# Output projection in 14 tiles of 128 tokens, and a spare list made by TensorE

### What is the reference?

```python
# attention: out is [8, 224, 1024], then
return out @ Wo + bo + _lora(out, o_down, o_up, o_alpha)
...
x = x + _L0_xattn_ref(_layernorm(x, axis=-1), ctx_768, ...)
# feed-forward on xf = layernorm(x) in [1792, 512]
scores = jax.nn.softmax(xf @ w_gate, axis=-1)
weights, idx = jax.lax.top_k(scores, TOP_K)          # TOP_K = 2 of 8
oh = jax.nn.one_hot(flat_e, N_EXP, dtype=jnp.int32)
pos = (jnp.cumsum(oh, axis=0) * oh).sum(-1) - 1      # place in the expert's list
exp_x = exp_x.at[flat_e, pos_c].add(xf[tok] * vmask)
h = jnp.einsum('ecd,edf->ecf', exp_x, c_fc)
a, g = jnp.split(h, 2, axis=-1)
h = jax.nn.silu(a) * g
exp_out = jnp.einsum('ecf,efd->ecd', h, c_proj)
...
x = x + _L0_ffn_ref(_layernorm(x, axis=-1), w_gate, c_fc, c_proj)
```

### What does the change do?

The projection takes the tokens in 14 tiles of 128, without regard to the batches, in 7 groups of two. The 24 indirect DMAs for the spare entries are gone. In their place VectorE computes for each of the first 256 tokens and each expert the slot that the token would fill (zero if it is routed there), compares that with the numbers 1 to 128 into a one-hot matrix, TensorE multiplies a matrix of the token numbers with it in 16 matmuls that add up in one PSUM tile of 8 x 128, VectorE copies the result into an 8 x 128 list, and GpSimd writes this list by one DMA and waits for it to land before the first routed list. The projection's first load of attention output takes 256 tokens, from the first two batches. The pieces of the first expert's weights are split at other groups. The scratch list loses the dump area behind its slots.

```diff
-SPARE = 3
-assert SPARE * TQ >= 2 * STEP - 1
+SPARE = 2
+assert SPARE * P >= 2 * STEP - 1
 assert TOKENS == KMAX * STEP
 OC = ID // P
 XNS = 6
+TILES, GROUPS = TOKENS // P, TOKENS // (2 * P)
...
+def o_rows(dram, g):
+
+    return dram["oT"].rearrange("(c p) b n -> p c (b n)", p=P)[:, :, g * QT * P:(g + 1) * QT * P]
...
+W0_PIECES = {2: (0,), 3: (1, 2), 4: (3,), 5: (4, 5)}
...
+        number = sb("token_number", [P, SPARE, E, E], F32R)
+        slots_r, slots_i = view["slots"][:, 0], view["slots"][:, 1].bitcast(I32)
+        shift = sb("spare_shift", [P, SPARE, E])
+        spare_at = sb("spare_at", [P, SPARE, E])
+        spare_hot = w2[:, 0, 0:SPARE * E * STEP // D].rearrange("p c d -> p (c d)").rearrange("p (t e n) -> p t e n", t=SPARE, e=E)
+        spare_list = sb("spare_list", [E, STEP, 2])
...
-            def write_list(no, entry):
-                return nc.gpsimd.indirect_dma_start(out=dram["tokens"], out_offset=bass.IndirectOffsetOnAxis(ap=no, axis=0),
-                                                    in_=entry, in_offset=None)
-
-            def list_spare(g):
-
-                pool.wait_ge(spare_ready, g + 1)
-                for T in groups[g]:
-                    if T < SPARE:
-                        for e in range(E):
-                            write_list(spare_no[:, T, e:e + 1], spare_token[:, T]).then_inc(spared, 16)
+            def list_spares():
+
+                pool.wait_ge(blanked, 16)
+                pool.wait_ge(spare_ready, 1)
+                pool.dma_start(dram["tokens"].rearrange("(e k p) c -> e k (p c)", e=E, p=STEP)[:, 0],
+                               spare_list[:].rearrange("e p c -> e (p c)")).then_inc(spared, 16)
+                pool.wait_ge(spared, 16)
...
-            for b in range(B):
-                if b + 1 < B:
+            for b in range(GROUPS):
+                if b + 1 < GROUPS:
                     add_bias(b + 1)
-                if b == 2:
-                    pool.wait_ge(blanked, 16)
-                    list_spare(0)
                 if b == 3:
-                    list_spare(1)
-                    pool.wait_ge(spared, 16 * SPARE * E)
+                    list_spares()
                     list_routed(0)
                 if b >= 3:
                     list_routed(b - 2)
-            for g in range(B - 2, len(groups)):
+            for g in range(GROUPS - 2, len(groups)):
                 list_routed(g)
...
-                if t0 < SPARE:
-                    unrouted(g, t0, min(n, SPARE - t0))
-
-            def unrouted(g, t0, n):
-
-                of = slice(t0, t0 + n)
-                nc.vector.tensor_tensor(spare_at[:, 0:n], slot[:, 0:n], to_spare[:, of], ALU.add)
-                step(nc.vector.tensor_tensor(spare[:, 0:n], slot[:, 0:n], least[:, of], ALU.is_ge))
-                step(nc.vector.scalar_tensor_tensor(out=spare[:, 0:n], in0=both[:, g % 2, 0:n], scalar=1.0, in1=spare[:, 0:n],
+                if g == 0:
+                    unrouted()
+
+            def unrouted():
+
+                step(nc.vector.tensor_tensor(spare_at[:], slot[:], shift[:], ALU.add))
+                step(nc.vector.scalar_tensor_tensor(out=spare_at[:], in0=both[:, 0], scalar=1.0, in1=spare_at[:],
                                                     op0=ALU.is_lt, op1=ALU.mult))
-                step(nc.vector.tensor_tensor(spare[:, 0:n], spare[:, 0:n], spare_at[:, 0:n], ALU.mult))
-                nc.vector.tensor_tensor(spare_no[:, of], spare[:, 0:n], beyond[:, of], ALU.add).then_inc(spare_ready, 1)
+                for T in range(SPARE):
+                    nc.vector.tensor_tensor(spare_hot[:, T], slots_r.rearrange("p (o n) -> p o n", o=1).to_broadcast((P, E, STEP)),
+                                            spare_at[:, T].rearrange("p (e o) -> p e o", o=1).to_broadcast((P, E, STEP)),
+                                            ALU.is_equal).then_inc(spare_chosen, 1)
+
+            def spares():
+                dve.wait_ge(spare_found, 1)
+                nc.vector.tensor_copy(spare_list[:, :, 0].bitcast(I32), ps_u[:]).then_inc(spare_ready, 1)
...
                 norm(b)
-                if b >= 2:
-                    weights_low(b - 2)
-            choose(B - 3)
-            residual(NT - 2)
-            norm(B - 1)
-            place(B - 3)
-            weights_low(B - 3)
-            residual(NT - 1)
-            norm(B)
-            choose(B - 2)
-            choose(B - 1)
-            place(B - 2)
-            choose(B)
-            place(B - 1)
-            place(B)
+                for c in W0_PIECES.get(b, ()):
+                    weights_low(c)
+                if b == 3:
+                    spares()
+            choose(GROUPS - 3)
+            residual(TILES - 2)
+            norm(GROUPS - 1)
+            place(GROUPS - 3)
+            residual(TILES - 1)
...
+            def find_spares():
+
+                pe.wait_ge(spare_chosen, SPARE)
+                for n, (T, e) in enumerate((T, e) for T in range(SPARE) for e in range(E)):
+                    mm = nc.tensor.matmul(ps_u[:], number[:, T, e], spare_hot[:, T, e], start=(n == 0), stop=(n == SPARE * E - 1))
+                mm.then_inc(spare_found, 1)
...
+            for b in range(GROUPS):
                 multiply(b * QT)
+                if b == 3:
+                    find_spares()
                 if b >= 2:
                     rank(b - 2)
                 if b >= 1:
                     turn(b - 1)
...
-                            sp.wait_ge(out_stored[i], 16 * PAIRS // 2 + 16)
+                            sp.wait_ge(out_stored[i], 16 * 2 * PAIRS // 2 + 16)
...
```

More of the change, by code:

```diff
@@ L386, in late_views @@
     at = lambda lo, n: w[:, lo:lo + n]
-    words, n = OC * N, OC * RANK
-    return {"o_l": [at(2 * i * words, words).rearrange("p (c n) -> p c n", n=N) for i in range(2)],
-            "o_h": [at((2 * i + 1) * words, words).rearrange("p (c n) -> p c n", n=N) for i in range(2)],
+    words, n = OC * QT * P, OC * RANK
+    return {"o_l": [at(2 * i * words, words).rearrange("p (c n) -> p c n", n=QT * P) for i in range(2)],
+            "o_h": [at((2 * i + 1) * words, words).rearrange("p (c n) -> p c n", n=QT * P) for i in range(2)],
             "wo_h": at(KV_AT, OC * D).rearrange("p (c d) -> p c d", d=D),
@@ L397, in late_views @@
             "seen": rows[:, 5 * n + D:5 * n + D + OC],
[L398 to L404, removed]
+            "slots": rows[:, 2 * QT * D:2 * QT * D + 2 * STEP].rearrange("p (i n) -> p i n", i=2),
+            "xn": rows[:, 0:2 * QT * D].rearrange("p (t d) -> p t d", d=D),
+            "xnT": const["x_flat"][:, 0:QT * XC * P].rearrange("p (t c n) -> p t c n", t=QT, c=XC)}
+def o_rows(dram, g):
+    return dram["oT"].rearrange("(c p) b n -> p c (b n)", p=P)[:, :, g * QT * P:(g + 1) * QT * P]
 PIECE = 2 * F
 FC_PIECES, PIECES = XC, XC + FC * D // PIECE
+W0_PIECES = {2: (0,), 3: (1, 2), 4: (3,), 5: (4, 5)}
 def expert_weights(dram, stage, e):
@@ L433, in weight_piece, with list_tokens @@
     return w2[:, part, h:h + FC // 2].rearrange("p c d -> p (c d)")
+def list_tokens(nc, dram, no, entry):
+    return nc.gpsimd.indirect_dma_start(out=dram["tokens"], out_offset=bass.IndirectOffsetOnAxis(ap=no, axis=0), in_=entry, in_offset=None)
 def project(nc, dram, const):
@@ L450, in sem @@
             return ctx.enter_context(nc.semaphore(name))
-        xr = [sb(f"x_ring{i}", [TQ, QT, D])[:] for i in range(XRS)]
-        more_xn = sb("more_xn", [TQ, 2, D])
+        xr = [sb(f"x_ring{i}", [P, QT, D])[:] for i in range(XRS)]
+        more_xn = sb("more_xn", [P, 2, D])
         xn = [xn[:, i] for i in range(4)] + [more_xn[:, i] for i in range(2)]
-        bo = sb("bo_sb", [TQ, D])[:]
+        bo = sb("bo_sb", [P, D])[:]
         wg = sb("w_gate_sb", [P, XC, E])
-        eps = sb("eps2", [TQ, 1])
@@ L458, in project @@
[L458 to L469, removed]
-        blank = sb("blank_list", [E * KMAX, STEP, 2])
@@ L471, in project @@
[L471 to L485, removed]
+        eps = sb("eps2", [P, 1])
+        bn = sb("bn2", [P, XNS, 6])
+        mv = sb("mv2", [P, XNS, 2])
+        std = sb("std2", [P, XNS])
+        rstd = sb("rstd2", [P, XNS])
+        ones = sb("ones_r", [P, P])
+        tri = sb("tri", [P, P])
+        iota = sb("iota_e", [P, E])
@@ new lines, in project @@
+        logits = sb("logits", [P, TILES, E])
+        top = sb("top", [P, TILES, 8])
+        ids = sb("ids", [P, TILES], I32)
+        token = sb("token", [P, TILES, 2, 2])
+        place_no = sb("place_no", [P, TILES, 2], U32)
+        blank = sb("blank_list", [E * KMAX, STEP, 2])
+        order = sb("token_order", [P, SPARE])
+        number = sb("token_number", [P, SPARE, E, E], F32R)
+        slots_r, slots_i = view["slots"][:, 0], view["slots"][:, 1].bitcast(I32)
+        shift = sb("spare_shift", [P, SPARE, E])
@@ L486, in project @@
+        spare_at = sb("spare_at", [P, SPARE, E])
```

(151 more changed lines are left out.)

4 lines of the change are left out of this document (2 added, 2 removed).

### What did one profiled run look like?

How to read it: one execution, slowest core, us unless ns; L and a number is a source line. 1 busy time by engine, 2 the same in 40 slices (tenths; PEclk the granted TensorE clock), 3 DMA queues, 4 the chain that set the end, 5 groups by cost and what they waited for, 6 DMA issues and landing times. The chain is left out here.

```text
span 1756.7 us, 29937 instructions
## 1 busy us (share of the span) xinstructions
PE 1647.9 (94%) x11237; PEld 1463.8 (83%) x11238; DVE 1059.6 (60%) x2366; ACT 869.7 (50%) x1885; POOL 461.9 (26%) x714
## 2 busy tenths in 40 slices
PE   6899999999999999999999999796759999999997
PEld 3899999999999999999999999575648778888885
DVE  6677777777777777777777767663734434234321
ACT  5465566566566566566566566443323423233321
POOL 4122222222222222222222222336621222222111
PEclk9899999999999999999999999899869999999999
DMA  7010010010010010010010001376235554253422
GB/s 248 1 47 9 7 46 9 7 46 10 7 46 9 7 46 10 7 46 9 7 46 10 7 17 58 113 228 127 74 126 145 146 142 127 58 144 90 95 40 38
DMA packets 68540, 107.73 MB, mean 61 GB/s; under 512 B 18673, under 2 KB 41201, under 8 KB 68385
## 3 DMA queue, kind: packets, MB, share of 16 engines
q1 hardware_dynamic: 50496, 59.96, 12.4%
q0 software_dynamic: 9376, 17.41, 5.7%
q10 hardware_dynamic: 8544, 28.71, 4.6%
HBM read 82.55 MB, written 23.50 MB: 60 GB/s over the span
## 5 line engine op out<-in xcount | busy, mean ns | idle before, releaser
L1761 PE MATMUL ps_h<-w,x_rowsT 128*128 128x512 f32 x1152 | 279.6, 400 | 2.5 <-DVE x_rowsT L1708 1.4
L1297 DVE TENSOR_TENSOR pT_l<-ps_ring,pT_h 125x448 fp32r<-125x448 f32 x384 | 237.8, 620 | 63.4 <-ACT pT_h L1183 62.7
L1761 PEld LDWEIGHTS ps_h<-w,x_rowsT 128*128 128x128 f32 x1152 | 215.5, 189 | 53.9 <-DVE x_rowsT L1708 1.8
L1132 POOL TENSOR_TENSOR prob<-ipa_exp,rsum 112x8 f32<-112x8 f32 x128 | 25.8, 202 | 799.6 <-DVE rsum L1330 799.6
L1441 PE MATMUL ps_ring<-ident,prob 112*125 112x112 f32 x1536 | 228.7, 272 | 1.2 <-DVE pT_l L1297 1.0
L1136 POOL TENSOR_SCALAR prob<-prob,rsum 112x746 f32<-112x746 f32 x256 | 227.4, 901 | 0.0
L1215 ACT ACTIVATE prob<-ps_s,nmax 112x746 f32<-112x746 f32 x256 | 226.0, 885 | 0.0
L1441 PEld LDWEIGHTS ps_ring<-ident,prob 112*125 112x125 f32 x1536 | 208.0, 189 | 5.0 <-DVE pT_l L1297 1.8
L1183 ACT CAST pT_h<-ps_ring 125x448 fp32r<-125x448 f32 x384 | 206.9, 539 | 9.3 <-PE ps_ring L1441 0.8
L1419 PE MATMUL ps_ring<-ctxT_h,weights 128*128 128x376 f32 x768 | 206.2, 350 | 1.4 <-DVE ctxT_l L1279 1.4
L1459 PE MATMUL ps_ring<-pT_h,V 125*128 125x224 f32 x768 | 181.1, 281 | 17.6 <-DVE pT_l L1297 16.5
(11 more groups left out here) (214 smaller groups left out, 3107.8 us busy)
## 6 DMA issues: line engine op xcount, KB each, us to landing
stage<-in_L_ffn_c_fc ACTq DMA_DIRECT2D x6, 2304.0 KB, 8.5
stage<-in_L_ffn_c_proj ACTq DMA_DIRECT2D x6, 1536.0 KB, 9.7
oT_scratch<-oT SPq DMA_DIRECT2D x64, 112.0 KB, 2.3
weights<-oT_scratch SPq DMA_DIRECT2D x8, 896.0 KB, 8.3
stage<-in_L_ffn_c_fc SPq DMA_DIRECT2D x2, 3072.0 KB, 13.6
ctx_flat<-in_ctx SPq DMA_DIRECT2D x16, 375.0 KB
stage<-in_L_ffn_c_fc ACTq DMA_DIRECT2D x6, 768.0 KB, 5.5
x_flat<-in_x SPq DMA_DIRECT2D x8, 448.0 KB, 12.9
```

Of the source, the lines that this page charges most:

```text
L1297: last = nc.vector.tensor_tensor(pT[1][at], ps[0:KC, 0:4 * TQ].rearrange("p (c n) -> p c n", c=4), pT[0][at].bitcast(F32), ALU.subtract)
L1761: mm = nc.tensor.matmul(ps_h[:, j], xT[:, a, c], W1[buf][:, m, c, j * 512:(j + 1) * 512], start=(n == 0), stop=(n == 3 * XC - 1))
```

### How fast was the old version?

| what | value |
| --- | --- |
| time, median of 3 runs | 1759.65 us (1756.23 to 1763.89) |
| the profiled execution | 1758.52 us, span 1756.7 us, mean granted clock 0.971 |
| TensorE matmuls busy | 1647.9 us, 94% of the span |
| TensorE weight loads busy | 1463.8 us, 83% |
| VectorE busy | 1059.6 us, 60% |
| ScalarE busy | 869.7 us, 50% |
| GpSimd busy | 461.9 us, 26% |
| output projection, first matmul of it to the feed-forward's first transpose | 1128.81 to 1294.88 us |

### What was predicted before the run?

TensorE was taken to set the projection's pace while fed. Gains of 13.8, 17.1 and 3.3 us, together 34, less about 2 and 1 to 3 us of costs, gave net about 31 us: 1728 us, range 1714 to 1744.

### Did it help?

The kernel now needs 1.7% less time.

The changed kernel takes 1729.99 us (median of 4, 1727.56 to 1731.26), the kernel before 1757.94 us in the same comparison. The ratio is 0.9833, 95% interval 0.9811 to 0.9855: 28 us, 1.7%, faster.

What follows compares the result with a forecast made beforehand.

Steps and rivals of the forecast that it cites:

- Two tiles fewer take one group of 13.8 us out: Output projection on TensorE: a 128-token tile costs what a 112-token one does, so one two-tile group goes: 13.8 us.
- The hole came from GpSimd's queue: Before 1234.82 TensorE waits 17.12 us: 24 spare lists, their landing and eight routed lists delay GpSimd's bias add, making VectorE late.
- The change replaces the 24 by one transfer, and so the hole closes: In the projection, one small transfer puts the bias ahead of VectorE again and removes TensorE's hole: 17.1 us.
- The two slow tiles behind the hole give back 3.3 us: TensorE's two projection tiles after the hole take 7.51 and 7.38 us instead of 5.8; 3.3 us more is regained.
- The list costs 2 us on TensorE, and 1 to 3 us where VectorE's and ScalarE's larger work is exposed: Projection costs: 16 small matmuls about 2 us; comparisons, list copy and operands one seventh larger another 1 to 3 us.
- The end of the stage and the feed-forward keep their lengths: The projection's serial end (rank, place, eight lists, table) keeps its length; the feed-forward part is the same work.
- The route to a slower kernel: Projection queues stand still for the list; the 17 us hole stays, a like one opens: about 1770 us; slower given 0.02.

### Why was the prediction right, and which terms were off?

The forecast was 1728 us, faster, within 1714 to 1744; measured were 1729.99 us. The main cause of the 28 us: the projection lost one of its eight groups of two tiles, about 14 us, and a hole of 17.12 us in TensorE's work. The hole had come from 24 indirect DMAs for the spare entries, which kept GpSimd from adding a later tile's bias. With these DMAs alone left out of the kernel before, the stage from the first projection matmul to the feed-forward fell from 166.1 to 143.5 us and the time to 1733.87 us; with the changed kernel it fell to 137.0 us.

Point by point:

- Two tiles fewer take one group of 13.8 us out, and a tile of 128 tokens costs no more than one of 112. Right. 24 matmuls for a tile took 5.75 us with 128 tokens and 5.8 with 112, and a group took 14.0 us from start to start with either where TensorE did not wait. Two kernels without any spare list, with 16 and with 14 tiles, differ by 13.4 us in the stage; they differ in the order of the weight pieces too, and the one with 14 tiles has two waits of about 1.5 us that the other has not.
- The hole came from GpSimd's queue, where 24 spare DMAs and their landing stood ahead of a bias add. Right, shown by leaving these DMAs out: the hole vanished, with the routed lists still ahead of that add and the load of x as before.
- The change replaces the 24 by one transfer, and so the hole closes. It closed, but the step gave the one transfer credit that it shares with the tile count. With 14 tiles and the spare entries still written by indirect DMA, 16 of them, the stage was 141.0 us and the time 1735.26 us: the hole was already gone. Leaving the lists' DMAs out takes 22.6 us off the stage (to 143.5), the 14 tiles with indirect DMAs take 25.1 us off (to 141.0), and the whole change 29.1, because both shorten the same hole. The list by TensorE with 16 tiles was not run.
- The two slow tiles behind the hole give back 3.3 us. This term was too large: 1.7 us. Before, the tiles took 7.51 and 7.38 us, with a mean granted clock of 0.74 to 0.77 over each. The first, behind the 17.12 us in which TensorE stood idle, ran at 0.50, the level of 1.2 GHz, until about 1238.5 and then at full speed, 2.4 GHz. The second fell to 0.50 again, behind a wait of 1.56 us. After, one tile still took 7.31 us, at a mean of 0.76, behind a wait of 2.61 us; a tile at full clock took 5.75.
- The list costs 2 us on TensorE, and 1 to 3 us where VectorE's and ScalarE's larger work is exposed. The 16 matmuls moved the next work by 1.0 us, half of the term. The larger cost is one that this step did not have. With the whole list path left out the stage was 6.9 us shorter, 130.0 us, and 5.0 us of that lie ahead of the last tile. GpSimd waits 9.99 us for VectorE to copy the list, so its eight routed lists end at 1211.1, and the bias add behind them falls on VectorE's routing. There an operation on two numbers took 3.01 us, TensorE waited 2.61 us and ran the next tile at the lower clock. With that bias add cut to 8 of 512 columns the operation took 0.41 us, the wait was gone, the tile took 5.74, and the stage was 2.7 us shorter.
- The end of the stage and the feed-forward keep their lengths. Right. The feed-forward took 461.8 us before and 462.1 after. The end of the stage, from the last tile's start, took 34.4 and 33.9 us.

The sum again with measured terms: 14.0 for the group, 17.1 for the hole, 1.7 for slow tiles, against 1.0 for the list's matmuls and 2.6 for longer waits for the routing (1.41, 2.61 and 1.36 us after, 1.27 and 1.56 around the hole before). That is 29.2 us up to the last tile's start, where 28.6 were measured (131.6 to 103.1); the end of the stage adds 0.5. The forecast's own terms, 34.2 less 3 to 5, come to 29 to 31, and it took the upper end, 31. Its slow-tile term was 1.6 too large, and its costs, 3 to 5 us, were near the 3.6 measured, but for another reason than the one given: so their closeness is luck. The gain was forecast at 31 us and measured at 28; the time of 1728 us came within 2 us only as the kernel before took 1757.94 us in the comparison and 1759.65 us in the runs that the forecast started from.

The route to a slower kernel, in which each queue stands still for the list, was half true: GpSimd did stand still for 10 us, but TensorE and VectorE did not, and the bias add was still in time to keep the hole from opening. With the 16 indirect DMAs that bias add came 5.5 us later still (1216.59 against 1211.11), and TensorE waited 2.71 us behind it.

What stays open: 2.0 of the 6.9 us between the kernel after and the one without the list path lie after the last tile's start, and nothing ties them to the list. With 14 tiles and 16 indirect DMAs, a spare list is written and that stretch took 32.0 us, as short as the 31.9 us without a list; it was 33.9 in the kernel after. TensorE waits again in the two groups in which VectorE splits two weight pieces: 1.41 and 1.36 us in the kernel after, 1.49 and 1.69 without the list path, 1.41 and 2.46 with the bias add cut short. That these pieces cause the waits is read from the timeline and was not tried.

### What carries over to other kernels?

When a queue serves both bookkeeping and a producer that the main engine needs, price it by what stands ahead of the producer and by when it must be done: here 24 small DMAs of about 1.25 us and a landing wait of 8.49 us made VectorE wait 22.06 us for one bias add, and TensorE 17.12 us. Two changes that shorten the same queue do not add; measure each alone (22.6 and 25.1 us in the stage here, 29.1 together). After such a fix look at where the released work lands: here a bias add ran beside VectorE's routing, and cutting it short took 2.7 us off the stage.

### What did the runs show of the hardware that I had not expected?

A VectorE operation of 128 x 2 numbers took 3.01 us, against a median of 0.17 us of its kind in the same kernel. It started at 1210.64 and ended at 1213.65, just behind GpSimd's two bias adds (1211.11 to 1213.61); in the kernel with 16 indirect DMAs the same operation took 2.98 us beside the adds at 1195.94. It was held through both adds, not released between them. It had started ahead of the first add, while GpSimd's indirect DMA from 1208.67 was still under way until 1211.08. Beside such a DMA alone it took 0.41 us: so it was in the kernel with the short adds, where the DMA ran until 1207.65, the operation ended at 1207.61 and the adds began at 1207.67. The Trainium skill, page "SBUF — State Buffer", section "Who interferes with whom", says that `tensor_scalar` in a two-port mode and GpSimd take a shared port pair as an exclusive lock, so that the later one blocks until the first has finished. By that rule, the trace agrees in that the operation was held beside the full adds and not with the short ones (3.01 and 0.41 us). It differs in the order: the operation started 0.47 us ahead of the first add and still ended behind the second. Whether it ran in a two-port mode no run shows. In the kernel with 16 indirect DMAs a `tensor_tensor` of 128 x 16 numbers, which reads two inputs from SBUF, took 3.15 us beside the adds at 1216.59.

The other way round, GpSimd's indirect DMAs, mostly 0.96 us, took 2.41 us at 1208.67, beside a `tensor_tensor` of VectorE from 1208.51 to 1210.25 with both inputs in SBUF. Another took 4.16 us at 1226.88, beside two of those from 1226.78 to 1230.2:

```profile
1226.78 3.42 DVE L806 TENSOR_TENSOR w<-stage,w 128x1536 fp32r<-128x1536 f32 x2
1226.88 4.16 POOL L441 DMA_INDIRECT tokens_scratch<-token,place_no  x1 [0.30 <-issue]
```

The same section infers that `tensor_tensor` does not hold up the writing of DMA descriptors. For these indirect DMAs the trace differs, and it decides: they waited.
